# Sinkhorn routing: maxima in the first iteration alone, column sums from ScalarE's accumulator

**Profile.** The page is one execution under the profiler, slowest core; times in us unless marked ns, Lnnn a source line. Parts: engine busy times, 40 slices in busy tenths (PEclk is TensorE's granted clock), DMA queues, the critical chain, the costliest instruction groups (busy, mean ns, idle before and its releaser), DMA issues. The chain is left out here.

```text
span 2361.3 us, 47616 instructions
## 1 busy us (share of the span) xinstructions
PE 2109.1 (89%) x17566; PEld 1476.8 (63%) x17598; DVE 1517.3 (64%) x2983; ACT 1272.4 (54%) x2058; POOL 1085.5 (46%) x1260
## 2 busy tenths in 40 slices
PE   6799999996985699979999989944999999999998
PEld 5466666664663488746666658832676676676675
DVE  5677777775996655547888746676555555555553
ACT  2366676653442355636666645443655655645643
POOL 2788888841220222136665223302455355355353
PEclk9899999997997799999999999966999999999999
DMA  5000000000002233211111000042345345345332
GB/s 230 1 2 1 0 0 0 0 1 7 9 7 72 99 133 137 84 43 33 27 27 27 1 17 16 11 143 95 91 110 110 74 109 111 73 109 111 73 83 28
DMA packets 66920, 136.03 MB, mean 58 GB/s; under 512 B 11200, under 2 KB 52368, under 8 KB 59920
## 3 DMA queue, kind: packets, MB, share of 16 engines
q1 hardware_dynamic: 37264, 87.65, 10.7%
q0 software_dynamic: 29568, 47.21, 10.0%
HBM read 100.22 MB, written 34.60 MB: 57 GB/s over the span
## 5 line engine op out<-in xcount | busy, mean ns | idle before, releaser
L3406 ACT ACTIVATE f_h<-bank,f_b 128x512 f32<-128x512 f32 x256 | 176.2, 688 | 275.3 <-PE bank L176 268.6
L176 PE MATMUL ring<-f_w2hi,f_hidhi 128*128 128x256 f16 x1024 | 280.0, 273 | 6.1 <-DVE f_hidlo L3449 3.8
L3449 DVE TENSOR_TENSOR f_hidlo<-f_h,f_hidhi 128x512 f16<-128x512 f32 x256 | 177.2, 693 | 167.2 <-ACT f_hidhi L3407 166.8
L176 PE MATMUL ring<-f_w2lo,f_hidhi 128*128 128x256 f16 x1024 | 279.9, 273 | 0.0
L176 PE MATMUL ring<-f_w2hi,f_hidlo 128*128 128x256 f16 x1024 | 279.8, 273 | 0.0
L3506 POOL DMA_INDIRECT out<-f_y,f_to_row x128 | 201.9, 1577 | 97.0 <-DVE f_y L3464 51.2
L176 PE MATMUL bank<-f_xthi,f_w1hi 128*128 128x512 f16 x512 | 194.1, 379 | 0.3 <-DVE f_xtlo L3427 0.3
L176 PE MATMUL bank<-f_xtlo,f_w1hi 128*128 128x512 f16 x512 | 194.0, 379 | 0.0
L176 PE MATMUL bank<-f_xthi,f_w1lo 128*128 128x512 f16 x512 | 194.0, 379 | 0.0
L3407 ACT ACTIVATE f_hidhi<-bank,f_b 128x512 f16<-128x512 f32 x256 | 174.4, 681 | 0.0
L3491 POOL DMA_INDIRECT f_xg<-tokens,f_from_row x128 | 148.8, 1162 | 47.9 <-issue 34.5
(11 more groups left out here) (626 smaller groups left out, 5992.9 us busy)
## 6 DMA issues: line engine op xcount, KB each, us to landing
f_raw<-in_e_w SPq DMA_DIRECT2D x32, 1024.0 KB, 5.4
c_raw<-in_e_w SPq DMA_DIRECT2D x16, 1024.0 KB, 5.6
slots_out<-c_y SPq DMA_DIRECT2D x40, 128.0 KB, 4.1
x<-in_x SPq DMA_DIRECT2D x1, 4096.0 KB
tokens<-c_xn SPq DMA_DIRECT2D x16, 256.0 KB, 2.6
tokens<-f_xn SPq DMA_DIRECT2D x16, 256.0 KB, 2.6
out<-x SPq DMA_DIRECT2D x1, 4096.0 KB, 15.2
wb<-in_wb SPq DMA_DIRECT2D x1, 3096.0 KB, 31.6
```

What stands on the lines that cost most here:

```text
L176: mm = pe.matmul(out, left[a], right[b], start=first and n == 0, stop=last and n == 2)
L3406: act.activation(h32[n % 4][:, :], src, ACT.Gelu_apprx_tanh, bias=bias).then_inc(sig["h_full"], 1)
L3449: dve.tensor_tensor(hid_v[1][:, it, at], h32[n % 4][:, :], hid_v[0][:, it, at], ALU.subtract).then_inc(sig["h_lo"], 1)
```

**Old kernel.**

| what | value |
|---|---|
| median of 3 runs | 2361.9 us (2360.11 to 2362.22) |
| the profiled execution's own time | 2363.06 us |
| its span in the profile | 2361.3 us |
| TensorE busy | 2109.1 us (89%) |
| VectorE busy | 1517.3 us (64%) |
| ScalarE busy | 1272.4 us (54%) |
| GpSimd busy | 1085.5 us (46%) |

**Reference program.**

```python
def _sinkhorn(logits, n_iters=6, tau=1.0):
    t = logits / tau
    for _ in range(n_iters):
        t = t - logsumexp(t, axis=-2, keepdims=True)   # over the 16 experts
        t = t - logsumexp(t, axis=-1, keepdims=True)   # over the tokens
    return jnp.exp(t)
...
gate_logits = jnp.einsum('bnd,ed->ben', x, gate_query)
affinity = _sinkhorn(gate_logits / jnp.exp(log_temp))
gates, idx = jax.lax.top_k(affinity, CAP)
```

**Change tried.** In the first iteration everything stays as it was but the sum over tokens. In iterations two to six no maxima are taken and nothing is shifted by them: the exponential reads the bank that TensorE wrote, and the subtractions read it too. In all six the sum over tokens comes from the accumulator output of the exponential and no longer from a reduction on VectorE. The loops of the three engines run five times, with the first iteration written out ahead of them.

```diff
 @block.tensor
-    with pe.Fori(0, STEPS) as i:
-        now = pe.snap(i + 1)
...
+    to_experts(1)
+    with pe.Fori(1, STEPS) as i:
+        to_tokens(i)
+        to_experts(pe.snap(i + 1))
 @block.scalar
...
-            act.wait_ge(sig[f"neg_top_ready{g}"], now)
-            act.activation(w[g][:, :], by_expert[g], ACT.Exp, bias=neg_top[g][:, :]
-                           ).then_inc(sig[f"e_w_ready{g}"], 1)
...
+    for g in range(GROUPS):
+        act.wait_ge(sig[f"shifted_ready{g}"], 1)
+        act.activation(w[g][:, :], shifted[g][:, :], ACT.Exp).then_inc(sig[f"w_ready{g}"], 1)
+    log_totals(1)
+    for g in range(GROUPS):
+        act.wait_ge(sig[f"neg_top_ready{g}"], 1)
+        act.activation(w[g][:, :], by_expert[g], ACT.Exp, bias=neg_top[g][:, :], accum_out=e_total[g][:, :]
+                       ).then_inc(sig[f"e_total_ready{g}"], 1)
+    log_e_totals(1)
+    with act.Fori(1, STEPS) as i:
+        now = act.snap(i + 1)
+        for g in range(GROUPS):
+            act.wait_ge(sig[f"by_token_ready{g}"], now)
+            act.activation(w[g][:, :], by_token[g], ACT.Exp).then_inc(sig[f"w_ready{g}"], 1)
+        log_totals(now)
+        for g in range(GROUPS):
+            act.wait_ge(sig[f"by_expert_ready{g}"], now)
+            act.activation(w[g][:, :], by_expert[g], ACT.Exp, accum_out=e_total[g][:, :]
+                           ).then_inc(sig[f"e_total_ready{g}"], 1)
+        log_e_totals(now)
 @block.vector
...
+    with dve.Fori(1, STEPS) as i:
         now = dve.snap(i + 1)
...
+        totals(now)
         for g in range(GROUPS):
             dve.wait_ge(sig[f"log_total_ready{g}"], now)
-            dve.wait_ge(sig[f"by_expert_ready{g}"], i)
-            dve.tensor_tensor(v(t_tok[g][:, :]), v(shifted[g][:, :]), wide(log_total[g]), ALU.subtract
+            dve.tensor_tensor(v(t_tok[g][:, :]), v(by_token[g]), wide(log_total[g]), ALU.subtract
                               ).then_inc(sig[f"t_tok_ready{g}"], 1)
         for g in range(GROUPS):
             dve.wait_ge(sig[f"e_log_ready{g}"], now)
-            dve.tensor_scalar(t_exp[g][:, :], by_expert[g], neg_top[g][:, :], e_log[g][:, :],
-                              ALU.add, ALU.subtract).then_inc(sig[f"t_exp_ready{g}"], 1)
+            dve.tensor_scalar(t_exp[g][:, :], by_expert[g], e_log[g][:, :], None, ALU.subtract
+                              ).then_inc(sig[f"t_exp_ready{g}"], 1)
```

More of the change, by code:

```diff
@@ L3150, in _, with to_experts @@
             def _(pe):
-                with pe.Fori(0, STEPS) as i:
-                    now = pe.snap(i + 1)
+                def to_experts(now):
                     for g in range(GROUPS):
@@ L3158, in _, with to_tokens @@
                         mm.then_inc(sig[f"by_expert_ready{g}"], 1)
+                def to_tokens(now):
                     for g in range(GROUPS):
@@ L3168, in _, with log_totals @@
                 act.preload_act_table_set("natural_log_exp_and_others")
[L3169 to L3173, removed]
+                def log_totals(now):
                     for g in range(GROUPS):
@@ L3176, in _, with log_e_totals @@
                         act.activation(log_total[g][:, :], total[g][:, :], ACT.Ln).then_inc(sig[f"log_total_ready{g}"], 1)
-                    for g in range(GROUPS):
-                        act.wait_ge(sig[f"neg_top_ready{g}"], now)
-                        act.activation(w[g][:, :], by_expert[g], ACT.Exp, bias=neg_top[g][:, :]
-                                       ).then_inc(sig[f"e_w_ready{g}"], 1)
+                def log_e_totals(now):
                     for g in range(GROUPS):
@@ L3189, in _, with totals @@
             def _(dve):
+                def totals(now):
+                    for g in range(GROUPS):
+                        dve.wait_ge(sig[f"w_ready{g}"], now)
+                        dve.tensor_reduce(total[g][:, :], v(w[g][:, :]), AX.X, ALU.add).then_inc(sig[f"total_ready{g}"], 1)
                 src = logits[:, :].rearrange("p (g b t e) -> p g t b e", g=GROUPS, b=EB, t=NT)
@@ L3196, in _ @@
                     ins.then_inc(sig[f"by_token_ready{g}"], 1)
-                with dve.Fori(0, STEPS) as i:
-                    now = dve.snap(i + 1)
[L3200 to L3209, removed]
+                for g in range(GROUPS):
+                    dve.wait_ge(sig[f"by_token_ready{g}"], 1)
+                    dve.tensor_reduce(top[g][:, :], v(by_token[g]), AX.X, ALU.max).then_inc(sig[f"top_ready{g}"], 1)
@@ new lines, in _ @@
+                for g in range(GROUPS):
+                    dve.wait_ge(sig[f"top_ready{g}"], 1)
+                    dve.tensor_tensor(v(shifted[g][:, :]), v(by_token[g]), wide(top[g]), ALU.subtract
+                                      ).then_inc(sig[f"shifted_ready{g}"], 1)
+                totals(1)
+                for g in range(GROUPS):
+                    dve.wait_ge(sig[f"log_total_ready{g}"], 1)
+                    dve.tensor_tensor(v(t_tok[g][:, :]), v(shifted[g][:, :]), wide(log_total[g]), ALU.subtract
+                                      ).then_inc(sig[f"t_tok_ready{g}"], 1)
@@ new lines, in _ @@
+                for g in range(GROUPS):
+                    dve.wait_ge(sig[f"by_expert_ready{g}"], 1)
+                    dve.tensor_reduce(neg_top[g][:, :], by_expert[g], AX.X, ALU.max, negate=True
+                                      ).then_inc(sig[f"neg_top_ready{g}"], 1)
+                for g in range(GROUPS):
+                    dve.wait_ge(sig[f"e_log_ready{g}"], 1)
+                    dve.tensor_scalar(t_exp[g][:, :], by_expert[g], neg_top[g][:, :], e_log[g][:, :],
+                                      ALU.add, ALU.subtract).then_inc(sig[f"t_exp_ready{g}"], 1)
@@ L3214, in _ @@
                                           ).then_inc(sig[f"t_tok_ready{g}"], 1)
                     for g in range(GROUPS):
[L3217 to L3222, removed]
```

**After the run.** Run time stayed within half a per cent, down by 0.39%.

The changed kernel takes 2352.02 us (median of 7 runs, 2349.88 to 2354.57), the kernel before 2361.35 us (7 runs, 2359.47 to 2362.36). The ratio is 0.9961 with a 95% interval of 0.9952 to 0.9971: faster by 9.3 us (6.8 to 11.3 by the interval), where 6.1 us and at best 8.7 us had been forecast (2361.9 - 2353.2). The changed kernel's profiled execution took 2349.88 us and its span is 2348.1 us.

A forecast was written before the change was run, and what follows sets the result against it. The latency of the normalization's serial chain was taken as the bound: about 1.65 us saved an iteration, 8.3 us in five, less 2.2 us for the accumulator, gives 6.1 us and 2355.8 us, range 2353.2 to 2358.6.

The forecast's parts named there:

- That the stage is one chain in series, and what it loses the kernel loses: Normalization, 1563 to 1604 us: nothing overlaps it, latency sets its 6.65 us iteration, and the kernel loses what it loses.
- The row maxima: Iterations two to six: without row maxima and shift the exponential starts 1.25 us earlier; reading the bank costs some 0.07.
- The column maxima: Iterations two to six: second exponential starts 0.45 us earlier; the subtraction with one scalar operand may save 0.05.
- The accumulator: All six iterations: handing it out takes ScalarE about 0.18 us, twice an iteration, 2.2 us lost.
- That taking the column sum off VectorE gains next to nothing: Sum over tokens: the first group's 0.45 us on VectorE lies beneath the second group's exponential, so dropping it gains almost nothing.
- The rival by which the kernel would have been slower: Accumulator holds ScalarE 0.8 us each time: 9.6 us lost against 8.3 won, 2363.2 us; chance of slower 0.03.
- That less idling could help TensorE's clock: Before the experts TensorE idles less, which can only help its clock of 0.52 there; no gain in us given.

**Why the forecast had the direction right and the size too small.**

The main cause of the measured gain: two groups of numbers hand a chain back and forth between ScalarE, VectorE and TensorE, nothing else runs beside it, and taking the maxima out of five of six iterations made an iteration shorter by 1.86 us (1.20 for the row maxima and the shift, 0.66 for the column maxima with their bias), the accumulator by another 0.12. The iteration fell from 6.65 to 4.66 us, the stage from 40.47 to 30.11 us, and the kernel from 2361.35 to 2352.02 us (ratio 0.9961, 0.9952 to 0.9971). The forecast was 2355.8 us, with 2353.2 to 2358.6 as its range: the gain of the stage was put at 6.1 us where it is 10.36. That the shorter chain gives the gain held. The step that failed is the exchange of the reduction for the accumulator, which was put at 2.2 us lost and gained 0.7 us in the kernel before.

- *That the stage is one chain in series, and what it loses the kernel loses: right.* The stage gave 10.36 us, the stretch behind it moved by 0.3 us, and the times differ by 9.3 us, in an interval of 6.8 to 11.3.
- *The row maxima, put at 1.18 us an iteration (1.25 for the earlier start less 0.07): right.* With them put back alone the iteration took 5.86 us in place of 4.66. The deduction rested on a price for reading the bank, from an exponential that read it with a bias; the one without takes 0.384 us, not 0.47, and not 0.416 as from the ordinary tile. So the total is right in part by luck: without the row maxima the exponential starts 1.22 us earlier and not 1.25, and the steps behind it take 0.02 us more and not 0.07.
- *The column maxima, put at 0.50 us an iteration: too small.* With them put back alone it took 5.32 us, 0.66 more. The piece left out is the bias. It went with the maximum, and a bias tile of zeros put back alone cost 0.60 us over the stage, 0.12 an iteration: 470 ns an exponential against 384.
- *The accumulator, put at 2.2 us lost: the step that failed.* Its read was priced well, 0.19 us against 0.18, and then twelve of them were added in series. It runs under the end of the activation ahead of it, the next activation starts before it ends, and what is left of it falls into a gap that was there: the second group's input reaches ScalarE 0.43 us after the first's. The exponentials follow each other by 0.43 us with the read and without. Put beside a reduction that stays in place, the reads cost 0.09 us an iteration, because the next step waits for the read, and 0.57 us over the stage (31.50 against 30.93 us). In the kernel before, the accumulator alone brought the stage from 40.47 to 39.75 us: 0.72 us gained, 2.9 us off the forecast.
- *That taking the column sum off VectorE gains next to nothing, since it was hidden: wrong as well.* A kernel with both the reads and the reduction took 31.50 us for the stage, the changed kernel, with the reads alone, 30.11: the reduction was worth 1.39 us, 0.24 an iteration. With the reduction back and no reads the first group's logarithm started 0.87 us after its exponential and not 0.80, and the subtraction behind it another 0.08 us later, because the second group's reduction held VectorE. The forecast looked at the logarithm's wait and not at that of the step after it.
- *Not seen: the turn that nobody reads.* Rewriting TensorE's loop dropped the last turn to token layout. Put back alone it makes the stage 0.37 us longer.

So of the 4.3 us between forecast and measurement in the stage, 2.9 belong to the exchange of the reduction for the accumulator (about 1.6 to the reads and 1.4 to the reduction, as the changed kernel prices them), 0.6 to the bias and 0.37 to the dropped turn. The remaining 0.4 are small: the rest of the column maxima's term is 0.24, the row maxima's 0.08, and 0.1 is a slip in the sum, whose four terms (1.25 - 0.07 + 0.45 + 0.05) make 1.68 us an iteration and 8.4 in five, where 1.65 and 8.3 were used.

The rival by which the kernel would have been slower, an accumulator that holds ScalarE for 0.8 us each time, is far off; the whole read takes 0.19 us. That less idling could help TensorE's clock did not show: in this stage it was granted 0.51 before and 0.52 after, about the lower of its two levels (1.2 of 2.4 GHz), and from a turn's start to the step that it releases it took 0.73 us before and 0.72 after.

One thing stays open. Profiles differ by up to 4.3 us in where the stage begins, with the same instructions ahead of it; what makes that difference was not found. What follows the stage differs as well, by 2.4 us. It is why the whole time of one run cannot judge a change of this size, and the stage in the trace can.

**What to carry to other kernels.**

Price an added instruction by the pitch of the instructions around it, not by its own length: a short read between two long activations, the second of which waits for its input anyway, hides for the most part (two reads of 0.19 us cost 0.09), and a read that replaces work on another engine frees that engine for the step behind, which here was worth more than the read cost (0.24 us). When an operand goes (here the bias), look what the instruction costs without it. In a chain of two interleaved groups each engine's order is worth a look: taking a group's logarithm at once, and both halves group by group, brought the iteration from 4.66 to 4.33 us, which is what the steps of one group take one after another.

**What the runs showed of the hardware that was not expected.**

- The accumulator's read is a separate instruction of 0.19 us. It starts 0.1 us before the activation ahead of it ends, and the next activation starts before it ends: with a bias an exponential of 0.47 us and its read take 0.46 us together.
- A bias tile costs an exponential of 128x256 86 ns (470 against 384), even if it holds zeros.
- An exponential without a bias that reads the bank is shorter than one that reads an ordinary tile: 384 ns against 416 ns. The Trainium skill, "VectorE: DVE Perf Modes", section "Specifications", says that ScalarE sits closer to PSUM, where the banks are; these two rows fit that, but no run shows that it is the reason. The groups by line, the changed kernel first, then the kernel before (line, engine, operation, names, shapes, xcount | busy us, mean ns | idle before):

```profile
L3199 ACT ACTIVATE f_weights<-bank 128x256 f32<-128x256 f32 x10 | 3.8, 384 | 6.1 <-PE bank L3163 5.8
...
L3173 ACT ACTIVATE f_weights<-f_shifted 128x256 f32<-128x256 f32 x12 | 4.5, 416 | 11.8 <-DVE f_shifted L3205 11.8
```

- VectorE's reciprocal of 128x128 numbers from a bank took 0.95 us, over twice the 0.42 us of a pass over 256 columns; one of 128x16 took 0.23 us.
